# Layer norms of rows: three of the seven tiles of a group scaled by ScalarE, with a bias made by VectorE

## What was changed

Of each group's seven tiles VectorE now scales four and ScalarE three, as `x * (1/sd) + mid` with `mid = -mean / sd`, which VectorE makes for all seven tiles in one small instruction. ScalarE does its three after the root of the next group and ahead of moving out its own group. TensorE, the store and GpSimd's copy now wait for both engines. The waits for `rest_ready` in `sp` and `pool` are like the one shown for `pe`.

```diff
@@ norm_phase
+        mid = s.sb("mid", [P, 2, GT])
...
+        HT = GT - 3
@@ vector
                     if i >= 2:
+                        dve.wait_ge(rest_ready, i - 1)
                         dve.wait_ge(transposed, KD * (i - 1))
...
                     dve.wait_ge(stats_ready, i + 1)
-                    for t in range(GT):
+                    nc.vector.scalar_tensor_tensor(mid[:, b], mv[:, b, :, 0], -1.0, sd[:, b], ALU.mult, ALU.mult).then_inc(inverted, 1)
+                    for t in range(HT):
                         last = nc.vector.tensor_scalar(rows[:, b, t, :], row_of(i, t), mv[:, b, t, 0:1], sd[:, b, t:t + 1],
                                                        ALU.subtract, ALU.mult)
                     last.then_inc(rows_ready, 1)
@@ scalar
                     act.wait_ge(stats_ready, i + 1)
                     if i >= 2:
                         act.wait_ge(rows_ready, i - 1)
+                        act.wait_ge(rest_ready, i - 1)
                     nc.scalar.activation(sd[:, i % 2], mv[:, i % 2, :, 1], ACT.Sqrt, bias=k.eps[:, 0:1]).then_inc(sd_ready, 1)
 
                 root(0)
                 for i in range(NG):
                     if i + 1 < NG:
                         root(i + 1)
+                    act.wait_ge(inverted, i + 1)
+                    if i >= 2:
+                        act.wait_ge(transposed, KD * (i - 1))
+                        if keep is not None:
+                            act.wait_ge(kept, i - 1)
+                        if save is not None:
+                            act.wait_ge(saved[i % 2], 16 * (i // 2))
+                    for t in range(HT, GT):
+                        last = nc.scalar.activation(rows[:, i % 2, t, :], row_of(i, t), ACT.Identity, bias=mid[:, i % 2, t:t + 1], scale=sd[:, i % 2, t:t + 1])
+                    last.then_inc(rest_ready, 1)
                     for c in range(KD):
                         act.wait_ge(transposed, KD * i + c + 1)
@@ tensor
                     pe.wait_ge(rows_ready, i + 1)
+                    pe.wait_ge(rest_ready, i + 1)
```

More of the change, by code:

```diff
@@ L528, in norm_phase @@
         sd = s.sb("sd", [P, 2, GT])
+        mid = s.sb("mid", [P, 2, GT])
         rows = s.sb("rows", [P, 2, GT, D])
         pt = s.ps("pt", [P, 2, KD, 1024])
-        stats_ready, sd_ready, rows_ready, transposed, evacuated, kept, order = (s.sem(n) for n in (
-            "stats_ready", "sd_ready", "rows_ready", "transposed", "evacuated", "kept", "order"))
+        stats_ready, sd_ready, inverted, rows_ready, rest_ready, transposed, evacuated, kept, order = (s.sem(n) for n in (
+            "stats_ready", "sd_ready", "inverted", "rows_ready", "rest_ready", "transposed", "evacuated", "kept", "order"))
+        HT = GT - 3
         if stream is not None:
@@ L551, in _ @@
                         sp.wait_ge(rows_ready, i + 1)
+                        sp.wait_ge(rest_ready, i + 1)
                         sp.dma_start(came[:, i % 3], stream[:, (i + 3) * GT:(i + 4) * GT, :]).then_inc(fetched[i % 3], 16)
@@ L638, in _ @@
                         pool.wait_ge(rows_ready, i + 1)
+                        pool.wait_ge(rest_ready, i + 1)
                         nc.gpsimd.tensor_copy(keep[:, i * GT:(i + 1) * GT, :], rows[:, i % 2]).then_inc(kept, 1)
```

## The computation

```python
def _layernorm(x, axis=-1, eps=1e-05):
    m = jnp.mean(x, axis=axis, keepdims=True)
    v = jnp.var(x, axis=axis, keepdims=True)
    return (x - m) / jnp.sqrt(v + eps)
...
edge_index = jnp.stack([src, dst])
xn = _layernorm(x, axis=-1)
x = x + _L0_gnn_ref(xn, ...) + _L0_mix_ref(xn[None], ...)[0]
x = x + _L0_ffn_ref(_layernorm(x, axis=-1)[None], ...)[0]
xn = _layernorm(x, axis=-1)
x = x + _L1_gnn_ref(xn, edge_attr_64, edge_weight, edge_index, ...) + _L1_mix_ref(xn[None], ...)[0]
x = x + _L1_ffn_ref(_layernorm(x, axis=-1)[None], ...)[0]
```

## The kernel as it stood

| | before |
|---|---|
| time, median of 3 runs | 9020.66 us (9003.07 to 9021.59) |
| the profiled execution's own time | 9022.55 us |
| its span | 9020.9 us |
| mean granted TensorE clock | 0.909 of full speed |
| busy: PE / VectorE / ScalarE / GpSimd | 77% / 67% / 29% / 44% of the span |
| PE's 14 transposes, all uses of line 626 | 490 instructions, 98.1 us busy |
| VectorE's scaling, line 593 | 245 tiles of 128x256 in the five phases |

### One profiled run, no edit

How to read it: one execution, slowest core, us unless ns; L and a number is a source line. 1 busy time by engine, 2 the same in 40 slices (tenths; PEclk the granted TensorE clock), 3 DMA queues, 4 the chain that set the end, 5 groups by cost and what they waited for, 6 DMA issues and landing times. The chain is left out here.

```text
span 9020.9 us, 150547 instructions
## 1 busy us (share of the span) xinstructions
PE 6931.3 (77%) x40389; PEld 4657.6 (52%) x40390; DVE 6011.1 (67%) x10436; ACT 2660.3 (29%) x5618; POOL 3941.1 (44%) x3816
## 2 busy tenths in 40 slices
PE   3288837988888357788478888888888888698595
PEld 3144425768778222466345555555555555465363
DVE  5346645866666689777448888888888888623123
ACT  4024421025555211344113333333333333222121
POOL 4657775557777200000125555555555555100202
PEclk8699967999999689999789999999999999899797
DMA  2100001122222510000335555565555556311222
GB/s 71 42 5 3 3 5 28 26 56 55 54 56 54 124 52 0 1 0 0 108 123 167 166 167 167 165 170 165 167 167 167 166 168 164 85 39 38 75 74 85
DMA packets 576322, 772.97 MB, mean 86 GB/s; under 512 B 197700, under 2 KB 429112, under 8 KB 574496
## 3 DMA queue, kind: packets, MB, share of 16 engines
q0 software_dynamic: 204224, 479.24, 20.6%
q1 hardware_dynamic: 371986, 292.42, 11.2%
HBM read 673.81 MB, written 98.61 MB: 86 GB/s over the span
## 5 line engine op out<-in xcount | busy, mean ns | idle before, releaser
L2866 POOL DMA_INDIRECT kept_XT<-ktable,edge_coli x1248 | 1299.7, 1041 | 1053.3 <-PE edge_pacc L2990 708.0
L2957 PE MATMUL edge_pq<-kept_X,edge_MT 128*128 x3312 | 964.7, 424 | 65.7 <-issue 34.1
L1551 POOL DMA_INDIRECT gate_gs<-gate_stable,gate_idx x800 | 847.2, 1059 | 311.1 <-issue 254.1
L3067 ACT ACTIVATE sums_acc<-edge_pacc x1632 | 636.9, 390 | 1132.3 <-PE edge_pacc L2990 1112.2
L2990 PE MATMUL edge_pacc<-kept_XT,edge_M 128*128 128x264 f32 x2448 | 918.6, 463 | 0.0
L242 POOL DMA_INDIRECT gate_slots<-places_chunk x768 | 804.7, 1048 | 252.3 <-issue 232.6
L2957 PEld LDWEIGHTS edge_pq<-kept_X,edge_MT 128*128 128x128 f32 x3312 | 510.4, 192 | 485.0 <-issue 476.9
L2989 PE MATMUL edge_pacc<-edge_zb 128*128 128x264 bf16 x1632 | 487.5, 299 | 192.4 <-DVE kept_XT L3186 182.3
L2866 POOL DMA_INDIRECT edge_rest<-ktable,edge_coli x416 | 444.2, 1068 | 311.1 <-PE edge_pacc L2990 196.1
L3123 DVE TENSOR_TENSOR kept_XT<-kept_XT,edge_pep 128x1024 f32<-128x1024 f32 x312 | 381.1, 1221 | 192.8 <-PE edge_pep L2937 172.9
L3039 ACT ACTIVATE edge_MT<-edge_pmt 128x512 f32<-128x512 f32 x414 | 247.2, 597 | 880.7 <-PE edge_pmt L2944 810.8
(11 more groups left out here) (651 smaller groups left out, 14069.1 us busy)
## 6 DMA issues: line engine op xcount, KB each, us to landing
edge_attr<-in_edge_attr SPq DMA_DIRECT2D x1664, 32.0 KB
gate_row<-gate_rows SPq DMA_DIRECT2D x102, 256.0 KB
early_experts<-gate_y SPq DMA_DIRECT2D x98, 256.0 KB, 2.2
combine_y<-early_experts SPq DMA_DIRECT2D x28, 896.0 KB, 9.4
edge_mask<-step_mask SPq DMA_DIRECT2D x824, 28.2 KB
kept_XT<-ktable,edge_coli POOLq DMA_INDIRECT x1248
kept_XT<-in_L_ffn_w SPq DMA_DIRECT2D x16, 1024.0 KB, 9.6
gate_gs<-gate_stable,gate_idx POOLq DMA_INDIRECT x800
```

The source lines that it names most:

```text
L1551: nc.gpsimd.indirect_dma_start(gs[:, g[1] % 2, u, :], None, stable, bass.IndirectOffsetOnAxis(ap=idx[:, g[1] % 2, u:u + 1], axis=0)).then_ ...
L2866: nc.gpsimd.indirect_dma_start(kv(g, h)[:, n % HG, H1:], None, ktable, bass.IndirectOffsetOnAxis(ap=coli[:, g[1] % 2, n:n + 1], axis=0)).t ...
L2957: last = nc.tensor.matmul(pq[:, m, j % 2 * D:(j % 2 + 1) * D], MT[:, q % 2, j, :], qf[:, bass.ds(r[0], D)], start=True, stop=True)
L3067: nc.scalar.activation(accf[:, bass.ds(r[3], VP)], pacc[:, bass.ds(r[2], VP)], ACT.Copy).then_inc(flushed.sem, 1)
```

## Measured

Change in run time: +0.24%.

| | before | after |
|---|---|---|
| median of 18 runs | 9009.58 us (9003.07 to 9025.24) | 9032.15 us (9024.23 to 9044.14) |
| ratio after to before, 95% interval | | 1.0024 (1.0017 to 1.0031) |
| span of the profiled execution | 9020.9 us | 9042.5 us |

The account below looks back on a forecast made before the run. VectorE was taken to set the pace before, and a loop through TensorE and ScalarE after. Longer turns less the earlier start gave 2 to 3 us a phase, 4 in ln4, about 13 us in all: 9032 us, range 9010 to 9050 us.

Parts of the forecast that it names:

- VectorE sets the pace before: In the five phases TensorE transposes 3.25 us, then waits 2.13 us for VectorE's rows; after the change VectorE alone needs about 4.5 us.
- A loop closes through ScalarE's program order: TensorE waits for ScalarE's three tiles, which follow its moves and root: 5.9 to 6.0 us at 1.2 GHz, 4.5 to 4.9 at 2.4.
- Three activations with two per-partition operands: ScalarE's three tiles: 0.32 us per 256-column activation plus about 0.17 us for two operands, about 1.6 us to their end.
- The six turns: Group turns within each phase: about 33.5 us after the change against 30 us or so before.
- an earlier start: The first group of each phase comes 0.5 us earlier, taken off the longer turns.
- a third of the groups: Share of groups in the phases taken as fast, with TensorE granted 2.4 GHz and the loop at 4.5 to 4.9 us.
- The sum: Five phases: 2 to 3 us more each, 4 in ln4, ln3 partly hidden behind its stream; about 13 us more.
- its three cases: Whole kernel's time: faster by over 0.2% given 0.12, within 0.2% 0.50, slower by over 0.2% 0.38.
- The way to the other side: TensorE at full clock in most groups, or three activations in 1.0 us: loop below 5.38 us, 2 to 3 us saved per phase, 9008 us.

## Afterwards

### Why the prediction was right, and where its sizes were off

- *VectorE sets the pace before, at 5.38 us a group.* Right: before the change the 14 transposes of a group took 3.25 us and TensorE then waited 2.13 us for VectorE's rows. With three of seven scalings gone it turned the first groups of ln2, the second of the five phases, round in 4.48 us (forecast: about 4.5); once ahead of TensorE it waited itself, 4.2 us for ScalarE's root before the last group.
- *A loop closes through ScalarE's program order.* Right, and it is the main cause of the 22.6 us. ScalarE's tiles of a group stand behind its moves of the group before, and these stand behind TensorE's transposes, which now wait for ScalarE's tiles. The turn was forecast at 5.9 to 6.0 us at 1.2 GHz and measured 5.97 us: 3.25 us from the start of the transposes to the second move, 0.82 us to the root, 0.19 us to the scalings, 1.57 us for three of them, 0.14 us to the next transposes. With ScalarE's root and scalings taken one group earlier, ahead of the moves, and the same instructions otherwise, the turn in ln2 was 4.44 us and the five phases, from first statistics to last move, took 197.8 us together, against 242.8 us with the change and 220.4 us before it; the kernel was then 0.17% faster than before instead of 0.24% slower.
- *Three activations with two per-partition operands take 1.6 us.* Measured 1.57 us, one of them 584 to 602 ns. The Trainium skill, ScalarE: Activation LUTs, section What ACT_TABLE_LOAD costs, gives a fixed part, a part per column and about 93 ns for each per-partition operand. An estimate worked out from its figures is 585 ns for 256 columns and two such operands, and the trace's median of 588 ns agrees.
- *The six turns from the first group's transposes to the seventh's take 33.5 us a phase against about 30 us before, less 0.5 us for an earlier start.* The start was right (8.08 against 8.56 us), and so were the 30 us (29.9 to 30.7 in the four phases without a stream). The six turns with the change measured 34.4 to 34.9 us there. This is the mis-sized term: a third of the groups was taken to run at 2.4 GHz. The mean transpose rose from 383 to 406 ns, where 421 ns is the median, at 1.2 GHz, and 272 ns the shortest, at 2.4 GHz; an estimate from these figures is that a quarter of the transposes was fast before and a tenth after. Under VectorE's pace a slow transpose cost nothing (5.38 us a turn in ln2 whether the 14 took 3.25 or 1.75 us); inside the loop it does (5.93 us with 3.22 us, 5.40 us with 2.68 us in ln5).
- *The sum.* Forecast about 13 us more, which with 2.5 us gained at the start leaves some 15.5 us for the turns; measured 22.6 us. In the traces the turns cost 21.9 us and the start gave 2.4 us back. A further 2.9 us, which the forecast had no term for, came after the start of the last group's transposes, most of it in ln2 and ln4, where these took 3.2 us and had taken 1.7 us at the higher clock before. Over half of the turns' 21.9 us is the last turn alone, 12.0 us in five phases: the last two groups were transposed back to back, or nearly so, before and now take a full turn. With only the last group given back to VectorE, 16.0 us of the phases' 22.3 us came back.
- *The time.* 9032 us was forecast and 9032.15 us measured, and so close a match is luck: the forecast stood on the three runs known then, with a median of 9020.66 us (13 us more would be 9034), and 18 runs gave 9009.58 us. A start that was 11 us too high made up for a cost that was nearly 10 us too low. The likeliest of its three cases, within 0.2%, didn't come; slower by over 0.2%, given 0.38, did, by a ratio of 1.0024.
- *The way to the other side, full clock in most groups, 2 to 3 us saved per phase and 9008 us.* It didn't come by itself (granted clock 0.54 to 0.62 in the four phases without a stream) but can be had: with transposes that nobody reads put into TensorE's gaps the granted clock was 0.86 to 0.92 in these phases, the turn 4.46 us in ln2 and mostly 4.84 us in ln4 (forecast 4.5 to 4.9), and the phases took 209.1 us, in the mean 2.3 us less than before the change (3.7 to 4.2 us in ln1, ln2 and ln5, 0.3 us in ln4, and 0.6 us more in ln3). The time was then level with the kernel before, a ratio of 0.9996 (0.9987 to 1.0005).

Open: the time recovered less than the phases did, by some 8 us in the run with the gaps filled and in the one with the scalings ahead, and the runs' scatter doesn't settle whether that is real; what lies outside the five phases took 8794.3 to 8810.3 us in the five traces, so single executions differ there by more than these 8 us. How far ln3's stream hid its longer turns was not tried; the loss there was 3.0 us, against 3.6 to 5.9 us in the others.

### What to carry to other kernels

Before work is moved to an engine with time to spare, follow one item of work through every engine's program order: if the new work on the helper must come before something that an earlier instruction of the same helper waits for, a pipeline becomes a loop, and its turn is the sum of the stages, however idle each engine is. Here, putting the new work one group ahead in that engine's order opened the loop, and all five phases became shorter than before the change. Count the drain of a pipeline too: with no statistics left to take, the last turn had cost only 3.0 to 3.8 us before, and with the loop it cost 4.9 to 5.8 us, over half of what the change lost.

### What the runs showed of the hardware

TensorE's clock could be raised with work that nobody reads. In ln2 of the changed kernel the granted clock was 0.54 (mostly 1.2 GHz), with TensorE busy 22.0 of 48 us in bursts of 14 transposes after gaps of 2.7 us. With 30 unread transposes ahead of the phase and 10 in each gap it was busy 24.8 of 39 us at 0.92, and every group's transposes there took 1.72 instead of 3.22 us; ln4 so filled held only 0.86, its first group still at 3.21 us and one of its fillings at 2.34 instead of 1.25 us. The Trainium skill, TensorE: Matmul & The Clock Gate, section What's actually happening, says that the clock follows how busy TensorE has lately been; these rows agree.
